# Two small two-input operations of VectorE written as one-input reductions in an attention kernel on 8 cores

## What was changed

Both operations keep their place in the list of VectorE and their result. `neg_m` (128x4) is reduced from the 128x4x2 tile `maxes` over its last axis. The sum of the two rows of `cols` is reduced over the rows, by a view with the axes exchanged, and goes into a new tile `col_sums` (128x8), from which the reciprocal reads; before it went back into the first row of `cols`. The waits and the semaphores stay.

```diff
-        cols, cols_inv = sb("cols", [P, 2, KT]), sb("cols_inv", [P, KT])
+        cols, col_sums, cols_inv = sb("cols", [P, 2, KT]), sb("col_sums", [P, KT]), sb("cols_inv", [P, KT])
...
-                    v.tensor_tensor(neg_m[:], maxes[:, :, 0], maxes[:, :, 1], ALU.min).then_inc(negm_done, 1)
+                    v.tensor_reduce(neg_m[:], maxes[:], AX.X, ALU.min).then_inc(negm_done, 1)
...
-                v.tensor_tensor(cols[rows, 0, :], cols[rows, 0, :], cols[rows, 1, :], ALU.add).then_inc(colsum_done, 1)
+                v.tensor_reduce(col_sums[rows, :], cols[rows].rearrange("p a k -> p k a"), AX.X, ALU.add).then_inc(colsum_done, 1)
...
-                v.reciprocal(cols_inv[rows, :], cols[rows, 0, :]).then_inc(recip_done, 1)
+                v.reciprocal(cols_inv[rows, :], col_sums[rows, :]).then_inc(recip_done, 1)
```

## What the kernel has to compute

```python
qkv = jnp.einsum('bnc,cd->bnd', x.reshape(B, N, C), qkv_w) + qkv_b     # x is _gn(x)
q = _apply_rope_cat(q, rope)
k = _apply_rope_cat(k, rope)
attn = jnp.einsum('bhqd,bhkd->bhqk', q * SCALE, k)
attn = jax.nn.softmax(attn, axis=-1)
out = jnp.einsum('bhqk,bhkd->bhqd', attn, v)
return jnp.einsum('bhwc,cd->bhwd', out, proj_w) + proj_b
...
x = x + _L0_conv_ref(_gn(x), ...)
```

## Baseline

| | |
|---|---|
| time, median of 3 runs | 574.23 us |
| span of the profiled execution, slowest core (2) | 571.9 us |
| spans of the eight cores | 561.1 to 571.9 us |
| TensorE busy | 514.8 us (90%) |
| VectorE busy | 457.2 us (80%), 627 instructions |
| ScalarE busy | 348.8 us (61%) |
| GpSimd busy | 337.7 us (59%) |
| the chain that ended last | PE 59%, DVE 25%, issue 8%, ACT 3%, DMA 3% |
| granted TensorE clock, mean of core 2 | 0.956 |

### Its profile

The page is one execution under the profiler, slowest core; times in us unless marked ns, Lnnn a source line. Parts: engine busy times, 40 slices in busy tenths (PEclk is TensorE's granted clock), DMA queues, the critical chain, the costliest instruction groups (busy, mean ns, idle before and its releaser), DMA issues.

```text
span 571.9 us, 6935 instructions; the slowest of 8 cores (561.1 to 571.9 us)
## 1 busy us (share of the span) xinstructions
PE 514.8 (90%) x2086; PEld 376.3 (66%) x2086; DVE 457.2 (80%) x627; ACT 348.8 (61%) x606; POOL 337.7 (59%) x185
## 2 busy tenths in 40 slices
PE   0599998989998999998999998999988978899997
PEld 0487666755686856776756876667766646677775
DVE  6665679689789989889997899678899689866665
ACT  0622466778476677866676786577676586554630
POOL 1100058668458796676995589667769686625510
PEclk9999799899899999998999999799998977999999
DMA  8537501231521434213506224233134362300007
GB/s 247 130 93 183 134 7 43 64 70 36 123 65 35 104 76 101 66 37 85 110 19 139 66 65 96 54 82 82 39 76 92 130 165 85 137 19 2 19 11 220
DMA packets 24228, 48.71 MB, mean 85 GB/s; under 512 B 9344, under 2 KB 9344, under 8 KB 24192
## 3 DMA queue, kind: packets, MB, share of 16 engines
q1 hardware_dynamic: 24192, 48.28, 33.0%
HBM read 19.80 MB, written 3.19 MB: 40 GB/s over the span
## 4 chain that ended last, share of the span: by engine, by line
PE 59%; DVE 25%; issue 8%; ACT 3%; DMA 3%; SPq 1%; POOL 0%; DVEq 0%; ACTq 0%
PE bx L979 16%; PE by L1083 7%; DVE maxes L812 7%; PE u L1060 5%; PE bx L997 5%; DVE p_lo L791 5%; PE u L1054 5%; PE st L1041 5%; PE st L1042 5%; PE st L979 4%; DVE raw_k L797 3%; DMA att<-xT 2%; DVE w_lo L780 2%; DVE neg_m L819 2%; DVE raw_q L797 2%
## 5 line engine op out<-in xcount | busy, mean ns | idle before, releaser
L594 ACT ACTIVATE p_hi<-st 128x512 fp32r<-128x512 f32 x192 | 114.6, 597 | 107.2 <-PE st L1042 105.8
L812 DVE TENSOR_REDUCE maxes<-by 128x1 f32<-128x512 f32 x192 | 125.0, 682 | 46.0 <-PE by L1083 45.5
L791 DVE TENSOR_TENSOR p_lo<-st,p_hi 128x512 fp32r<-128x512 f32 x192 | 129.4, 680 | 17.9 <-ACT st L595 17.5
L515 POOL TENSOR_TENSOR acc<-acc,p_hi 128x1024 f32<-128x1024 f32 x46 | 115.9, 2519 | 40.6 <-ACT p_hi L594 36.3
L595 ACT ACTIVATE st<-st 128x512 f32<-128x512 f32 x192 | 114.2, 595 | 0.0
L1060 PE MATMUL u<-p_lo,vs 128*128 128x512 f32 x192 | 80.1, 417 | 10.3 <-DVE p_lo L791 9.3
L512 POOL TENSOR_TENSOR acc<-p_hi 128x1024 f32<-128x1024 f32 x23 | 57.6, 2506 | 51.8 <-ACT p_hi L594 51.8
L1054 PE MATMUL u<-p_hi,vs 128*128 128x512 f32 x192 | 81.2, 423 | 1.3 <-issue 1.2
L1041 PE MATMUL st<-qa,ka 128*128 128x512 f32 x192 | 78.2, 407 | 2.5 <-ACT qb L632 2.5
L1042 PE MATMUL st<-qb,kb 65*128 65x512 f32 x192 | 78.0, 406 | 0.0
L979 PE MATMUL bx<-xn_hi,w_hi 128*128 128x512 f32 x174 | 74.2, 427 | 0.0
(11 more groups left out here) (209 smaller groups left out, 866.1 us busy)
## 6 DMA issues: line engine op xcount, KB each, us to landing
w_raw<-wqkv SPq DMA_DIRECT2D x16, 384.0 KB, 3.8
ka<-k_hi SPq DMA_DIRECT2D x24, 256.0 KB, 4.5
att<-xT SPq DMA_DIRECT2D x6, 512.0 KB, 8.6
rot<-raw_q SPq DMA_DIRECT2D x48, 64.0 KB, 2.0
qa<-q_hi SPq DMA_DIRECT2D x12, 256.0 KB, 3.0
qb<-q_hi SPq DMA_DIRECT2D x12, 256.0 KB, 3.7
qa<-raw_q SPq DMA_DIRECT2D x12, 256.0 KB, 4.3
kb<-raw_k SPq DMA_DIRECT2D x12, 256.0 KB, 4.1
```

What stands on the lines that cost most here:

```text
L515: g.tensor_tensor(acc[:], acc[:], p_hi[:, 2 * r:2 * r + 2], ALU.add).then_inc(acc_done, 1)
L594: a.activation(p_hi[:, k], st[:, n % ST], ACT.Exp, scale=SCALE).then_inc(hi_done, 1)
L791: v.tensor_tensor(p_lo[:, n % (KT // 2)], st[:, n % ST], p_hi[:, i % KT], ALU.subtract).then_inc(lo_done, 1)
L812: v.tensor_reduce(maxes[:, i // 2, i % 2:i % 2 + 1], by[:, bank], AX.X, ALU.max, negate=True).then_inc(y_free[bank], 1)
```

## Expected

It took TensorE as nearly full, fed by VectorE, whose fixed order is the second limit. Of some 30 us off VectorE, 14.4 us lay on the path; about a third given back left 574 - 10 = 564 us, range 556 to 571.

## Timing with the edit

Change in run time: -4.6%.

The changed kernel takes 546.95 us (median of 4 runs, 544.46 to 552.62) against 573.94 us for the kernel before on the same chip (median of 4). The ratio is 0.9541, 95% interval 0.9479 to 0.9603, which is 26 us faster and beyond the fast end of the forecast range (556 us). Times and ratios in this document leave disturbed executions out.

The account below looks back on a forecast made before the run.

Parts of the forecast that it names:

- A small two-input operation waits for GpSimd, and a one-input form doesn't: On VectorE, neg_m (163 to 1632 ns) and column sum (148 to 2366 ns) wait inside the instruction; one-input forms should escape.
- VectorE loses 19.4 and 10.9 us: VectorE busy time: 24 neg_m fall from 975 to 165 ns, 11 column sums from 1192 to 200 ns; some 30 us.
- 14.4 us of it are on the path, and a third is given back, since TensorE's list runs close beside, which leaves 10 us: On the chain: six neg_m (9.0 us) and three column sums (6.9 us), less 1.5 us kept; some 10 us gained.
- The stated way to be slower, that the reduction waits too or is slower by its stride: VectorE's 36 reductions: 0.2 us slower each, half on the path, gives 578 us; chance of slower by over 1% 0.04.

## Afterwards

### Why the gain was larger than predicted

**The main cause.** The pairwise minimum of the row maxima waited, as a two-input operation on SBUF, for what GpSimd was doing: 975 ns in the mean where its work takes 161. All of VectorE's fixed list behind it came late, and TensorE with it. Made one-input by itself, with the column sum left as it was, it brought the kernel to 545.4 us from 575.2 (ratio 0.9482, 0.9442 to 0.9523), all of the gain (both together: 546.95 us, ratio 0.9541). The column sum by itself gave 4.8 us (ratio 0.9916, 0.9873 to 0.9959), and nothing that can be measured on top of the minimum. That it is the time on VectorE which costs was shown by giving it back: with a one-input reduction of a constant tile (a filler, 0.8 or 1.0 us) ahead of each of the two changed operations, the kernel took 582.1 us (ratio 1.0111), and all of the gain was gone.

**Where the time went.** For each run, the mean over the eight cores of the span, of TensorE's waits for other engines (those of the start, for the statistics and the first weights, left out), and of what the low clock took, as an estimate: (1 - granted clock) x span.

| us, mean of 8 cores | span | waits of TensorE | lost to the clock | rest |
|---|---|---|---|---|
| before | 567.0 | 31.0 | 20.1 | 516.0 |
| changed kernel | 542.7 | 16.5 | 11.7 | 514.5 |
| minimum alone | 540.5 | 16.2 | 10.3 | 514.1 |
| column sum alone | 562.7 | 26.6 | 19.6 | 516.5 |
| changed, with the time filled up ahead of the two | 574.8 | 35.1 | 25.0 | 514.7 |
| the same fillers at other tiles | 559.2 | 26.4 | 18.0 | 514.8 |
| fillers behind the minimum instead of ahead | 575.8 | 35.1 | 26.2 | 514.4 |
| before, with GpSimd's additions narrowed | 528.8 | 6.9 | 8.7 | 513.2 |

The rest is the same within 3.5 us in eight runs: TensorE's own work and its waits of the start. Of the 24.3 us between before and after, 14.5 are waits and 8.4 the clock.

**A small two-input operation waits for GpSimd, and a one-input form doesn't: right.** The prediction read this from the spread of 163 to 1632 ns beside a steady reciprocal. In the trace a minimum that starts together with an operation of GpSimd ends with it (174.81 and 174.78 us), and with GpSimd's additions of the high probabilities narrowed from 128x1024 to 128x8 elements the unchanged two-input minimum had a median of 166 ns against 1020. The Trainium skill, "SBUF — State Buffer", section "Who interferes with whom", says that a VectorE instruction with two SBUF inputs contends with a GpSimd instruction that reads SBUF, because its second input comes through the interface that the two share. The trace agrees: the operation with two inputs in SBUF waits, the one with an input in PSUM is spared (p_lo, 0.68 us beside a busy GpSimd), and so is the one-input reduction (161 to 163 ns). That the shared interface is the reason, no run here shows.

**VectorE loses 19.4 and 10.9 us: right for the two.** They lost 19.5 and 11.3 us. Its busy time fell by 35.6 us, as other two-input operations came to wait less (the low part of the weights from 26.1 to 21.9 us).

**14.4 us of it are on the path, and a third is given back, since TensorE's list runs close beside, which leaves 10 us: wrong.** This is the step that failed, in two places. First, nothing was given back: TensorE's waits alone fell by 14.5 us in the mean of the cores. That this is so close to 14.4 is luck, for the operations' share of the chain that ended last did not tell what each was worth. The minimum had 8.0 us to lose there and took 14.8 us of TensorE's waits away by itself; the column sum had 6.4 us and took 4.4. Second, the sum had no term for the clock. When VectorE is late enough, TensorE stands idle; in the kernel before, after such a stretch of 1.93 us, its matmuls started 0.42 us apart instead of 0.23 for some microseconds, the lower of its two levels (1.2 and 2.4 GHz). The granted clock rose from 0.965 to 0.979 in the mean of the cores, worth 8.4 us, and from run to run in the table more waits go with more lost to the clock. That the idle stretches bring the low clock is read from the trace and from this common movement; no run changed the one without the other. The slowest core, which sets the time, is the one with the lowest clock before (core 2, 0.956, 571.9 us) and after (core 7, 0.968, 550.9 us).

**The stated way to be slower, that the reduction waits too or is slower by its stride: didn't happen.** Both reductions took 161 ns.

**Why the minimum and not the column sum.** It was not that TensorE waits for the minimum: with a filler of 0.8 us ahead of each minimum, and one of 1.0 us ahead of each column sum, the kernel took 582.1 us; with the 0.8 us fillers behind the minimum, where its result is in time, 583.2 us. What counts is the delay of the low parts and maxima that follow in VectorE's fixed order. The place in that order counts as well: the same fillers at other tiles cost 18 us instead of 33. A part of that is in the other operations, since VectorE's busy time rose by 31.8 us there and by 45.4 us with the fillers in place. With the minimum alone changed, TensorE's waits were already down to 16.2 us, and with both changed they were 16.5, so a shorter column sum had nothing left to win. Which tiles of VectorE's list have slack, and why, was not taken apart; that stays open.

### What to carry to other kernels

Where GpSimd is busy with operations on SBUF, look at the minimum and the maximum of small two-input operations of VectorE: one of 128x4 elements that takes between 163 and 1632 ns is waiting inside its own busy time, and the one-input form that does the same (a reduction over a pair) took 161 to 163 ns here. When such time is taken out of an engine that TensorE waits for, count TensorE's waits and then add what the granted clock gives back (here 8.4 us to 14.5). What an operation has on the chain that ended last is a poor price for it: 8.0 us there were worth 29.8 us of time for the minimum, and 6.4 us were worth 4.8 for the column sum. Shortening two operations of one list need not add up: here the minimum alone took all that there was.

### What was not expected of the hardware

- A wait removed shifts the other waits of the same kind: with the minimum alone changed, VectorE's busy time fell by 30.9 us where the operation itself lost 19.5; with one-input work of the same length put back ahead of both changed operations, the low part of the weights rose from 21.9 us to 32.6 us in all.
- An idle stretch of TensorE of 1.93 us was followed by matmuls at the lower clock, though TensorE had been busy for all of the 4 us ahead of 182 us. Not every such stretch did this: behind another of 1.93 us, which ended at 419.86 us in the same trace, the matmuls started 0.23 us apart as before.
- GpSimd's own operations hardly changed: its 46 accumulating additions took 2519 ns each before and 2565 ns after.
